# Order of the decay products and their exponentials in a chunked state-space stage

## The diff under test

TensorE's `scores` issues the decay products (with their waits) first, and the transposes and the scores product behind them. ScalarE issues `exp_d` and `exp_e` ahead of `turned`. No instruction is added or removed.

```diff
@@ ScalarE
+            exp_d(0)
             turned(0)
-            exp_d(0)
             to_states(0)
             evac_mix()
...
                 if c + 1 < NT:
-                    turned(c + 1)
                     exp_d(c + 1)
                     exp_e(c + 1)
+                    turned(c + 1)
                     if c + 1 < NT - 1:
                         to_states(c + 1)
@@ TensorE
             def scores(c):
                 at = slice(c * P + TAPS - 1, (c + 1) * P + TAPS - 1)
-                wait(pe, "bt_done", c)
-                wait(pe, "xs_done" if c else "conv_silu", c if c else NCONV)
-                for i in range(2):
-                    ins = pe.transpose(bank[6][:, i * P:(i + 1) * P], xBC[:, i, at], ident[:, :])
-                ins.then_inc(S["xbt_mm"], 1)
-                wait(pe, "att_done", c)
-                pe.matmul(bank[0][:, :].rearrange("p (h n) -> p h n", h=NH), xBC[:, 1, at], xBC[:, 2:6, at],
-                          start=True, stop=True).then_inc(S["g_mm"], 1)
                 pe.wait_ge(S["atri_done"], c + 1)
                 wait(pe, "expd_done", c)
...
                     pe.matmul(bank[2][:, :], ones[:, :], low, start=False, stop=True).then_inc(S["e_mm"], 1)
+                wait(pe, "bt_done", c)
+                wait(pe, "xs_done" if c else "conv_silu", c if c else NCONV)
+                for i in range(2):
+                    ins = pe.transpose(bank[6][:, i * P:(i + 1) * P], xBC[:, i, at], ident[:, :])
+                ins.then_inc(S["xbt_mm"], 1)
+                wait(pe, "att_done", c)
+                pe.matmul(bank[0][:, :].rearrange("p (h n) -> p h n", h=NH), xBC[:, 1, at], xBC[:, 2:6, at],
+                          start=True, stop=True).then_inc(S["g_mm"], 1)
```

## What the kernel has to compute

```python
cs = jnp.cumsum(a, axis=-1)
Ldec = jnp.where(tri, jnp.exp(cs[..., :, None] - cs[..., None, :]), 0.0)
Xdt = Xc * dtc[..., None]
att = jnp.einsum('bchqn,bchkn->bchqk', Cc, Bc) * Ldec
Yd = jnp.einsum('bchqk,bchkp->bchqp', att, Xdt)
dec_end = jnp.exp(cs[..., -1:] - cs)
states = jnp.einsum('bchq,bchqn,bchqp->bchpn', dec_end, Bc, Xdt)
Yo = jnp.einsum('bchqn,bchpn,bchq->bchqp', Cc, prev, jnp.exp(cs))   # prev: state from the chunks before
y = (Yd + Yo + D * xh) * silu(z)
return y @ w_out.T
```

## Baseline

| | |
|---|---|
| median of 3 runs | 729.06 us (728.52 to 732.83) |
| profiled execution | 729.14 us, span 727.3 us |
| PE busy | 698.0 us (96%) |
| DVE busy | 433.1 us (60%) |
| ACT busy | 295.9 us (41%) |
| POOL busy | 337.9 us (46%) |
| PE in the chain that ended last | 86% |
| DVE in that chain | 8% |

### Profiler output for the unedited kernel

One profiled execution on the slowest core, in us unless ns is written; L12 is line 12 of the kernel. 1 busy time (PEld: TensorE's weight loads), 2 busy tenths in 40 slices (PEclk: granted clock), 3 DMA queues, 4 the chain that ended last, 5 costly groups with the idle time before them and its releaser, 6 DMA issues.

```text
span 727.3 us, 8586 instructions
## 1 busy us (share of the span) xinstructions
PE 698.0 (96%) x3090; PEld 553.5 (76%) x3090; DVE 433.1 (60%) x785; ACT 295.9 (41%) x497; POOL 337.9 (46%) x279
## 2 busy tenths in 40 slices
PE   5999999999999999999999999999999999999990
PEld 4778447778878888888888878888888887888870
DVE  6688726997596443434465597343447764443497
ACT  4323256743342443524535243452553455303223
POOL 1110338863888574784540496566633014501521
PEclk9999999999999999999999999999999999999996
DMA  8997001000201110201200210210120003000002
GB/s 319 368 246 182 0 27 62 0 1 1 87 29 52 50 59 30 101 31 59 87 30 1 85 31 31 68 63 29 45 87 30 0 1 115 32 1 30 0 30 87
DMA packets 17177, 46.99 MB, mean 65 GB/s; under 512 B 2288, under 2 KB 2544, under 8 KB 16112
## 3 DMA queue, kind: packets, MB, share of 16 engines
q1 hardware_dynamic: 16272, 40.16, 15.7%
q0 software_dynamic: 864, 6.29, 4.2%
HBM read 44.35 MB, written 2.10 MB: 64 GB/s over the span
## 4 chain that ended last, share of the span: by engine, by line
PE 86%; DVE 8%; issue 2%; ACT 2%; POOL 1%; DMA 0%; ACTq 0%; POOLq 0%; DVEq 0%; SPq 0%
PE bank L1713 25%; PE bank L1715 25%; PE bank L1714 25%; PE bank L1797 4%; PE bank L1735 2%; DVE rest L1490 1%; PE bank L1822 1%; DVE rb L1642 1%; PE bank L1848 1%; PE bank L1846 1%; POOL rb L625 1%; DVE stat L1175 1%; PE bank L1854 1%; PE bank L1771 1%; PE bank L1764 1%
## 5 line engine op out<-in xcount | busy, mean ns | idle before, releaser
L1713 PE MATMUL bank<-xT_hi,up_hi 128*128 128x512 f32 x390 | 155.2, 398 | 8.7 <-DVE xT_lo L1237 7.9
L1715 PE MATMUL bank<-xT_hi,up_lo 128*128 128x512 f32 x390 | 153.1, 393 | 0.0
L1714 PE MATMUL bank<-xT_lo,up_hi 128*128 128x512 f32 x390 | 152.9, 392 | 0.0
L506 POOL TENSOR_TENSOR up_lo<-raw,up_hi 128x1024 fp32r<-128x1024 f32 (+1 forms) x35 | 75.4, 2160 | 154.8 <-ACT up_hi L716 154.8
L618 POOL TENSOR_TENSOR h_lo<-hT,h_hi 128x1024 fp32r<-128x1024 f32 (+3 forms) x46 | 86.7, 1911 | 76.4 <-ACT h_hi L716 76.4
L1713 PE MATMUL bank<-wd_hi,h_hi 128*128 128x512 f32 x264 | 103.8, 393 | 1.1 <-DVE rb L1642 1.0
L1715 PE MATMUL bank<-wd_hi,h_lo 128*128 128x512 f32 x264 | 103.0, 390 | 0.0
L1714 PE MATMUL bank<-wd_lo,h_hi 128*128 128x512 f32 x264 | 102.9, 390 | 0.0
L1713 PEld LDWEIGHTS bank<-xT_hi,up_hi 128*128 128x128 f32 x390 | 73.9, 190 | 26.3 <-DVE up_lo L1230 7.8
L1715 PEld LDWEIGHTS bank<-xT_hi,up_lo 128*128 128x128 f32 x390 | 73.8, 189 | 16.1
L1714 PEld LDWEIGHTS bank<-xT_lo,up_hi 128*128 128x128 f32 x390 | 73.9, 189 | 16.0 <-issue 0.5
(11 more groups left out here) (228 smaller groups left out, 1332.5 us busy)
## 6 DMA issues: line engine op xcount, KB each, us to landing
raw<-in_up_M SPq DMA_DIRECT2D x14, 512.0 KB, 3.2
wps<-in_wp POOLq DMA_DIRECT2D x6, 1024.0 KB, 12.2
raw<-in_up_F SPq DMA_DIRECT2D x11, 512.0 KB, 3.3
raw<-in_down_M SPq DMA_DIRECT2D x6, 512.0 KB, 3.5
raw<-in_w_in SPq DMA_DIRECT2D x5, 512.0 KB, 9.0
raw<-in_down_F SPq DMA_DIRECT2D x5, 512.0 KB, 3.5
raw<-in_up_E SPq DMA_DIRECT2D x10, 256.0 KB, 2.7
x_f<-in_xT SPq DMA_DIRECT2D x4, 512.0 KB, 7.1
```

The source lines that it names most:

```text
L506: pool.tensor_tensor(dst, src, hi.bitcast(F32), ALU.subtract).then_inc(S[f"w_lo{slot}"], 1)
L1713: pe.matmul(out, s_hi, m_hi, start=first, stop=False, skip_group_check=onto)
L1714: pe.matmul(out, s_hi, m_lo, start=False, stop=False, skip_group_check=onto)
L1715: return pe.matmul(out, s_lo, m_hi, start=False, stop=last, skip_group_check=onto)
```

## A guess before measuring

It took TensorE as fully busy in the middle chunks, with time movable only where it waits, and VectorE as ending the stage. -0.6 us at the start and +0.2 us late gave -0.4 us: 728.7 us, 8 in 10 between 727.0 and 730.6.

## On the chip

The kernel needs nearly the same time, 0.27% more.

The changed kernel takes 731.30 us (median of 20 runs, 730.50 to 733.96) against 729.52 us before (20 runs): a ratio of 1.0027, 95% interval 1.0017 to 1.0037. It is slower, by about a quarter of a per cent. The forecast was 728.7 us, 727.0 to 730.6. Executions of one kernel spread over some 4 us (728.52 to 732.83 for the kernel before), and the traces show TensorE at half clock for stretches of differing length; stages of the traces are therefore compared by their own length.

The account below looks back on a forecast made before the run.

Parts of the forecast that it names:

- 0.6 us won at the start: Near the start, around chunk 2: decay products fill TensorE's idle time; entered in the sum as -0.6 us.
- 0.2 us lost late: Chunk 6: decay products wait about 1.0 us for atri, VectorE hides most; entered as +0.2 us.
- The wait itself: Chunk 6: TensorE, free at 140.56 us, would wait about 1.0 us for atri, which ends at 141.60 us.
- VectorE hides most of it: Chunk 6: VectorE, never waiting between 125 and 163 us and ending the stage, should hide most of the 1.0 us.
- The gain of 0.4 to 0.9 us at the start: Chunk 2: 1.17 us of decay products fill TensorE's 0.99 us gap, atri landing near 109 us; net 0.4 to 0.9 us.
- The 0.35 us that the forecast charged for later copies of `mix`: Chunk 0: ScalarE waits for decay differences before its copies, delaying those of mix; some 0.35 us goes to the path.
- a dense chunk costs the same: Middle chunks: every product is kept and TensorE has no gap, 7.63 us busy of 7.63, so cost stays.
- The other side: Chunk 6's 1.0 us wait is not hidden and recurs in a second chunk: +2.0 - 0.6, 730.5 us; no separate chance.

Follow-up runs that it names:

- the delay alone: Kernel before, old order kept, with four extra 0.23 us TensorE products ahead of chunk 6's decay products: 730.97 us, ratio 1.0026 (1.0013 to 1.0040).

## Review

### Why the forecast was wrong

The forecast was a gain of 0.4 us (0.6 us won at the start, 0.2 us lost late); the medians show a loss of 1.8 us. The main cause of the measured 1.0027: with the decay products first, TensorE waits 0.91 us in chunk 6 for the masked decays `atri` from GpSimd, and this wait reaches the MLP, so that the chunk stage takes 59.83 us instead of 58.77. With chunk 6 alone put back into the old order the stage took 58.98 us and the kernel 1.0002 (0.9985 to 1.0019) of before. On top of it, in the profiled execution, TensorE's clock fell to half behind the small router products and cost 1.62 us; by the mean granted clocks on record, most executions of the changed kernel have such a fall, and a minority of those of the kernel before.

- **The wait itself was forecast right.** It was read as 141.60 us, where `atri` lands, less 140.56 us, where TensorE is free: about 1.0 us. It measured 0.91 us. That `atri` stands behind the residual addition on GpSimd, which waits 2.54 us for VectorE, was shown by letting GpSimd make `atri` ahead of that addition: TensorE's wait vanished, and the stage took 59.21 us.
- **"VectorE hides most of it" was the step that failed.** It rested on VectorE never waiting between 125 and 163 us. But an engine that does not wait still has only as much slack as its inputs come early. The last product of the projection that VectorE takes up at 157.57 us started at 156.77 us and took 0.39 us: 0.4 us of slack, for a wait of about 1 us. In the changed kernel, counted from the start of the stage, the projection ended 1.07 us later and VectorE took it up 0.69 us later, after a wait of 0.64 us: the slack hid 0.38 us. One small instruction of the normalization behind it (L1183) took 0.57 us instead of 0.20 and lost that again, so the MLP began 1.06 us later. (It took 0.20 us in the kernel before, 0.21 us with chunk 6 back in the old order, and 0.44 to 0.57 us in the other four; no run tests why.) With 0.92 us of TensorE work put into the old kernel's chunk 6, 0.75 us reached the MLP.
- **The gain of 0.4 to 0.9 us at the start did not come; the stage lost 0.21 us there.** With chunk 6 alone back in the old order the stage still took 58.98 us instead of 58.77. The estimate kept GpSimd's 2.92 us for `atri` and moved it earlier. It began 1.18 us earlier, but ran beside 2.19 us of VectorE's split of the output weights (105.11 to 107.89 us) where it had run beside 0.73 us of it, and took 3.80 us; it landed at 109.50 against 109.80 us. TensorE's wait changed its cause, from Xs to `atri`, and not its end (109.54, then 109.56 us), and the transposes now come behind the decay products. The 0.35 us that the forecast charged for later copies of `mix` did not show either: TensorE waits 0.69 us for them in both kernels. The Trainium skill's "GPSIMD Engine Reference", section "Key points", says that GpSimd shares its SBUF interfaces with VectorE and contends with VectorE instructions with two SBUF inputs. By that rule, the trace agrees: the split reads two SBUF tensors and took 2.78 us instead of 2.36, and single `atri` instructions took between 0.61 and 1.59 us. No run moved the split away to test it alone.
- **The fall of the clock was in no term.** From the router products on, the profiled execution of the changed kernel needed 47.39 us, that of the kernel before 45.77 us, though the change does not touch this part. The fall is not the changed kernel's alone, it is more frequent there. In the six traces of kernels that leave those products as they are, a mean granted clock of 0.990 goes with no fall, 0.987 and 0.988 with one, 0.985 and 0.986 with two. It was 0.988 or lower in 18 of 20 executions of the changed kernel, in 7 of 35 of the kernel before, and in 4 of 11 with chunk 6 alone back in the old order. With the old order and nothing but extra TensorE work in chunk 6 it was so in 8 of 12. So a delay in chunk 6 is enough to make the fall frequent, and the order itself isn't needed. Why a shift in time does so was not shown: wide products put between the small ones lengthened the stretch to about 6 us, and the clock was lost in both orders. The medians differ by 1.78 us, more than the 1.06 us of the stage and less than 1.06 + 1.62 us, which fits a fall that one kernel has in most executions and the other in few; that is argued, not shown.
- **That a dense chunk costs the same was right:** 7.63 us before, 7.61 us after. ScalarE's new order had no effect that these runs show: with TensorE's part alone the stage took 59.82 us and the kernel 730.88 us, 1.0026 (1.0015 to 1.0037) of before.

The other side was named, a wait in chunk 6 that is not hidden, but it was given too little weight. It had counted a wait of 1.0 us in two chunks against a gain of 0.6 us, to come to 730.5 us; in fact the wait came in one chunk, with no gain at the start to set against it, and the clock on top.

### What to carry to other kernels

Before an operand is asked for earlier, look up in each turn of the loop when its maker is done with it: here most turns had room, and the one where GpSimd stood behind a late VectorE had not. A busy engine hides a delay of its partner only by the time between the partner's end and its own start at their next hand-over, and that number can be read from the timeline. A moved operation gets a new neighbour, and its duration is to be taken from rows with that neighbour.

### What the runs showed of the hardware

- Behind 1.88 us of products with 8 columns, with TensorE never idle in the records, the granted clock fell from 1.00 to 0.50 for about 3 us in five of six traces (the change and four variants; the sixth, the kernel before, had the same stretch without a fall). This cost 1.6 us each time. By the mean granted clocks the kernel before falls too, in a few of its executions. The like stretch of the first layer (products with 4 columns, from 48.9 us in the kernel before) was followed by a fall too, from about 51.5 to 55 us, in the traces of the kernel with chunk 6 in the old order and of the one with the delay alone; it lies ahead of the stages compared here. The Trainium skill's "TensorE: Matmul & The Clock Gate", Part 1, says that the chip's activity window runs free and does not start with the kernel; what the traces show that agrees is that the first product at full speed came between 10.97 and 14.10 us after the start in these six traces, though the first product started within 0.2 us of 8 us in all of them.
- Small f32 products (two records each) and wide products in turn took 0.75 us a pair, where eight small ones in a row took 1.88 us (0.24 us each) and a wide one in its own kind's sequence 0.23 us. Eight wide products put between the small ones cost about 4 us instead of 1.84.
- GpSimd's four `atri` instructions took 2.34 us (from 120.98 us on in the changed kernel) beside VectorE instructions that read one operand from a matmul bank, 2.78 us in chunk 6 and 3.80 us beside VectorE's split, which reads two tensors of SBUF.
